# Two preactivated convolutions: statistics of three images on ScalarE, group sums on quadrants, one float32 image fewer

### What is the reference?

```python
def gn(v, G=16, eps=1e-5):
    g = v.reshape(B, G, C // G, H, W)
    m, s = g.mean((2, 3, 4), keepdims=True), g.var((2, 3, 4), keepdims=True)
    return ((g - m) / sqrt(s + eps)).reshape(v.shape)

def conv0(v, w, b):    # by FFT: pad v and w to 256x256, multiply, transform back
    sp = ifft2(einsum("bihw,oihw->bohw", fft2(pad(v)), fft2(pad(w)))).real
    return sp[:, :, 64:192, 64:192] + b

def conv1(v, w, b):    # 3x3, stride 1, padding 1
    return conv(v, w) + b

x = x + conv0(gn(x), w0, b0)
x = x + conv1(gn(x), w1, b1)
```

### What does the change do?

- The statistics of the source of images 1 to 3 no longer come from `bn_stats`. ScalarE goes over three rectangles of the image twice, as they are and squared, and accumulates both sums (`source_sums`); GpSimd makes triples of count, mean and rest from them (`triples`), which the aggregation on VectorE reads in place of the eleven results.
- A group sum after image 1 is done in two halves of two 64x64 products, first on the diagonal quadrants, later on the others, which add to the first.
- The product with `ones` and the square root are gone. VectorE finds the largest second moment with a transpose and a reduction, and a shift halves the exponent.
- `EARLY` goes from 1 to 2: image 1's small chains and the clearing of its edges run on VectorE.
- `WHOLE` goes from (3, 1) to (2, 1): image 2's first convolution has float16 operands.
- The parameters of the ordering are others, so the order on every engine is another.

```diff
...
@@ -43,6 +47,9 @@
 STATS = [(0, 12, 0, REG, 0), (12, 11, 0, REG, 1), (23, 11, 0, REG, 1),
          (0, 12, REG, SIDE - REG, 0), (12, 11, REG, SIDE - REG, 1), (23, 11, REG, SIDE - REG, 1),
          (34, 7, 0, SIDE, 2), (41, 7, 0, SIDE, 2), (48, 6, 0, SIDE, 3), (54, 6, 0, SIDE, 3), (60, 5, 0, SIDE, 3)]
+
+SUMMED = (1, 2, 3)
+RECTS = [(34, 31, 0, SIDE), (0, 34, REG, SIDE - REG), (0, 34, 0, REG)]
 XB = 5
 BANKS = 7
 PRODUCTS = ("hh", "hl", "lh")
@@ -63,20 +70,21 @@
 
 LAG = 2
 
-WHOLE = (3, 1)
-
-EARLY = 1
-
-FIRST, MARGIN = 43.35, 653.7
-STRETCH = (2.73, 2.73, 0.7)
-SOONER = (-11.4, -9.22)
-PATIENCE, RANK = 0.13, 0.15
+WHOLE = (2, 1)
+
+EARLY = 2
+
+FIRST, MARGIN = 31.17, 834.49
+STRETCH = (2.4, 2.02, 1.27)
+SOONER = (4.84, -5.32)
+PATIENCE, RANK = 0.2, 0.96
+SUM_TIME = 200.0
 COLUMN, ROUND, REST, DRAIN, HOP = 5 / 12, 5.7, 400.0, 300.0, 100.0
-TIME = dict(region=455, src=455, copy=dict(dve=220, act=172), power=155, rstat=700, add=610, evict=775, bound=690, pad1=720, wscale=690,
+TIME = dict(region=455, src=455, copy=dict(dve=220, act=172), power=600, rstat=700, add=610, evict=775, bound=690, pad1=720, wscale=690,
             scale=960, whi=715, wlo=(760, 3400), clear=540, edges=dict(dve=270, pool=540), chain=3100, sums=900, guard=2100, fold=3300,
-            mom=dict(dve=(330, 910), pool=(900, 1600)), means=dict(dve=(160, 350), pool=(400, 560)), var=520, pow=750, mend=650)
+            mom=dict(dve=(330, 910), pool=(900, 1600)), means=dict(dve=(160, 350), pool=(400, 560)), var=520, pow=750, mend=650, sum=370, triples=1300)
 TIME["pass"] = dict(dve=(200, 0.56), act=(278, 0.84))
-LEAD = 875.36
+LEAD = 678.27
 
 
 def shifts_of(n, images):
...
@@ -184,12 +198,19 @@
         on = "dve" if n < EARLY else "pool"
         for q, (r0, r1) in enumerate(PIECES):
             item(n, ("load", n, q), "dma", (95 if n == 0 else 80) * (r1 - r0), *(read(n - XB) if n >= XB else []))
-        for k, (r0, rows, c0, cols, q) in enumerate(STATS):
+        if n in SUMMED:
+            for r, (r0, rows, _, cols) in enumerate(RECTS):
+                item(n, ("sum", n, r), "act", 2 * TIME["sum"] + 2 * 0.84 * rows * cols, *[("load", n, q) for q in ((0, 1) if r0 == 0 else (2, 3))])
+            item(n, ("triples", n), "pool", TIME["triples"], *[("sum", n, r) for r in range(len(RECTS))], ("rects",),
+                 *after(("triples",), n, SUMMED[0]))
+        for k, (r0, rows, c0, cols, q) in enumerate(STATS if n not in SUMMED else []):
             item(n, ("stat", n, k), "dve", 150 + 1.04 * rows * cols, ("load", n, q))
-        item(n, ("src", n), "dve", TIME["src"], *[("stat", n, k) for k in range(len(STATS))], *after(("src",), n))
+        item(n, ("src", n), "dve", TIME["src"], *([("triples", n)] if n in SUMMED else [("stat", n, k) for k in range(len(STATS))]),
+             *after(("src",), n))
         for p, (_, rows) in enumerate(parts_of(n)):
             if whole(0, n):
-                item(n, ("op0", n, p), "dve", one_pass("dve", rows * REG) + TIME["edges"]["dve"], ("means", 0, n), ("rstd", 0, n))
+                item(n, ("op0", n, p), "dve", one_pass("dve", rows * REG) + TIME["edges"]["dve"], ("means", 0, n), ("rstd", 0, n),
+                     *([("op0", n, p - 1)] if p else []))
                 continue
             before = [] if whole(0, n - 1) else [("lo0", n - 1, len(parts_of(n - 1)) - 1)]
             item(n, ("d0", n, p), "act", one_pass("act", rows * REG), ("means", 0, n), *before)
@@ -207,20 +228,20 @@
         if whole(1, n):
             item(n, ("fold", n), "dve", 350, ("rstd", 1, n), ("base",), ("small",))
         else:
-            item(n, ("top", n), "act", 300, ("copy", 1, n))
-            item(n, ("power", n), "dve", TIME["power"], ("top", n), *after(("power",), n, WHOLE[1]))
+            item(n, ("power", n), "dve", TIME["power"], ("copy", 1, n), *after(("power",), n, WHOLE[1]))
             item(n, ("guard", n), "pool", TIME["guard"], ("power", n), ("wlo", 1), *after(("fold",), n),
                  *([("done1", n - 2)] if n - 2 >= WHOLE[1] else []))
             item(n, ("wscale", n), "dve", TIME["wscale"], ("guard", n))
             item(n, ("fold", n), "pool", TIME["fold"], ("wscale", n), ("rstd", 1, n))
         for p, (r0, rows) in enumerate(pieces_of(n)):
             if whole(1, n):
-                item(n, ("op1", n, p), "dve", one_pass("dve", rows * SIDE), ("pad1", n), ("rstd", 1, n))
+                item(n, ("op1", n, p), "dve", one_pass("dve", rows * SIDE), ("pad1", n), ("rstd", 1, n),
+                     *([("op1", n, p - 1)] if p else []))
                 continue
             item(n, ("d1", n, p), "act", one_pass("act", rows * SIDE), ("pad1", n))
-            item(n, ("hi1", n, p), "act", one_pass("act", rows * SIDE), ("d1", n, p), ("rstd", 1, n),
+            item(n, ("hi1", n, p), "act", one_pass("act", rows * SIDE), ("d1", n, p), ("rstd", 1, n), *([("hi1", n, p - 1)] if p else []),
                  *([("done1", n - 2)] if n - 2 >= WHOLE[1] else []))
-            item(n, ("lo1", n, p), "dve", 200 + 1.045 * rows * SIDE, ("hi1", n, p))
+            item(n, ("lo1", n, p), "dve", 200 + 1.045 * rows * SIDE, ("hi1", n, p), *([("lo1", n, p - 1)] if p else []))
         for k in range(CH1):
             item(n, ("evict", n, k), "act", TIME["evict"], ("job", n, 1, k))
             if k % 2:
@@ -334,9 +355,13 @@
                 free[on] = start + time
                 order[on].append(name)
             elif on == "pe":
+                what, *args = name
                 rounds.append((start, -1, name, 0))
-                what, *args = name
-                reader = ("scale", *args) if what == "wsum" else ("top" if args[0] and not whole(1, args[1]) else "copy", *args[1 if args[0] and not whole(1, args[1]) else 0:])
+                if by_halves(name):
+                    rounds.append((start + REST, -1, name, 1))
+                for d in range(2):
+                    sets[d] = max(sets[d], start) + SUM_TIME
+                reader = ("scale" if what == "wsum" else "copy", *args)
             if name[0] in ("evict", "add"):
                 banks.append((start + time + HOP, finished[name[1], int(name[0] == "evict"), name[2]][1]))
             continue
...
@@ -599,7 +630,11 @@
 
             def aggregate(n, kind):
                 settle()
-                nc.vector.bn_aggr(mvs[kind][n][:], bn[n % XB][:].rearrange("p k s -> p (k s)")).then_inc(aggregated[kind], 1)
+                of = bn[n % XB][:].rearrange("p k s -> p (k s)")
+                if n in SUMMED:
+                    dve.wait_ge(tripled, SUMMED.index(n) + 1)
+                    of = of[:, 6 * N0:6 * N0 + 9] if kind == 0 else of[:, 0:6 * N0 + 6]
+                nc.vector.bn_aggr(mvs[kind][n][:], of).then_inc(aggregated[kind], 1)
 
             def source_moments(n):
                 aggregate(n, 0)
@@ -633,7 +668,7 @@
                 aggregate(n, 1)
 
             def copy(kind, n):
-                dve.wait_ge(sums[kind], n + 1)
+                dve.wait_ge(sums[kind], 2 * n + 2)
                 nc.vector.tensor_scalar(grouped[kind][n][:], psg[:, 2 * kind:2 * kind + 2], PAD_K, None,
                                         ALU.mult).then_inc(copied[kind], 1)
 
@@ -678,9 +713,13 @@
                                                ALU.add).then_inc(folded, 1)
 
             def power_of_two(n):
-                dve.wait_ge(topped, n + 1 - WHOLE[1])
-                nc.vector.tensor_scalar(power[n][:].bitcast(I32), top[n][:].bitcast(I32), EXPONENT, None,
+
+                dve.wait_ge(copied[1], n + 1)
+                step(nc.vector.transpose(spread[:], grouped[1][n][:, 1:2].to_broadcast([P, Q])))
+                step(nc.vector.tensor_reduce(most[:], spread[:], AXIS.X, ALU.max))
+                nc.vector.tensor_scalar(power[n][:].bitcast(I32), most[:].bitcast(I32), 1, EXPONENT, ALU.logical_shift_right,
                                         ALU.bitwise_and).then_inc(power_ready, 1)
+                dve.wait_ge(power_ready, n + 1 - WHOLE[1])
 
             def low0(n, p):
                 r0, rows = parts_of(n)[p]
@@ -733,14 +772,20 @@
         def _(act):
             def copy(kind, n):
 
-                act.wait_ge(sums[kind], n + 1)
+                act.wait_ge(sums[kind], 2 * n + 2)
                 nc.scalar.activation(grouped[kind][n][:], psg[:, 2 * kind:2 * kind + 2], ACT.Identity,
                                      scale=PAD_K).then_inc(copied[kind], 1)
 
-            def top_of(n):
-
-                act.wait_ge(copied[1], n + 1)
-                nc.scalar.activation(top[n][:], psg[:, 4:5], ACT.Sqrt, scale=4.0 * PAD_K).then_inc(topped, 1)
+            def source_sums(n, r):
+
+                r0, rows, c0, cols = RECTS[r]
+                for q in ((0, 1) if r0 == 0 else (2, 3)):
+                    act.wait_ge(x_in[n % XB][q], 16 * (n // XB + 1))
+                if n - 2 in SUMMED:
+                    act.wait_ge(summed, 2 * len(RECTS) * (SUMMED.index(n - 2) + 1))
```

(80 more changed lines are left out.)

### Where does the old version spend its time?

One profiled execution on the slowest core, in us unless ns is written; L12 is line 12 of the kernel. 1 busy time (PEld: TensorE's weight loads), 2 busy tenths in 40 slices (PEclk: granted clock), 3 DMA queues, 4 the chain that ended last, 5 costly groups with the idle time before them and its releaser, 6 DMA issues.

```text
span 213.6 us, 7498 instructions
## 1 busy us (share of the span) xinstructions
PE 206.9 (97%) x3099; PEld 126.3 (59%) x3099; DVE 141.4 (66%) x300; ACT 123.8 (58%) x156; POOL 99.6 (47%) x332
## 2 busy tenths in 40 slices
PE   7999999999999999999999999999999999999991
PEld 2445447535533776675656787776677785555550
DVE  2887889959997698968888878453774664162000
ACT  2001000033178956968897578878896887797322
POOL 6012401353873474758785775187637634600000
PEclk9999999999999999999999999999999999999998
DMA  6989990004032788860694433721360436436337
GB/s 232 412 302 387 403 392 22 0 2 101 0 103 49 277 277 284 315 211 6 249 311 114 159 75 98 199 61 47 101 201 0 103 101 199 101 98 199 101 98 196
DMA packets 12369, 35.18 MB, mean 165 GB/s; under 512 B 2288, under 2 KB 2544, under 8 KB 12336
## 3 DMA queue, kind: packets, MB, share of 16 engines
q1 hardware_dynamic: 12336, 34.71, 50.3%
HBM read 17.93 MB, written 16.78 MB: 162 GB/s over the span
## 4 chain that ended last, share of the span: by engine, by line
PE 86%; SPq 5%; issue 3%; DMA 3%; ACTq 0%; POOL 0%; ACT 0%
PE acc L1017 81%; DMA x<-x 3%; PE acc L953 2%; SPq L514 2%; PE psg L940 2%; SPq L531 1%; PE psg L942 1%; ACTq L384 0%; SPq L543 0%; PE psg L949 0%; SPq L541 0%; SPq L532 0%; SPq L540 0%; SPq L533 0%; SPq L539 0%
## 5 line engine op out<-in xcount | busy, mean ns | idle before, releaser
L1017 PE MATMUL acc<-lo,w_hi 64*64 64x512 f16 x672 | 79.3, 379 | 0.0
L1017 PE MATMUL acc<-hi,w_hi 64*64 64x512 f16 x672 | 77.6, 379 | 0.0
L1017 PE MATMUL acc<-hi,w_lo 64*64 64x512 f16 x672 | 77.0, 379 | 0.0
L787 ACT ACTIVATE stage<-acc,out_bias,unscale 128x512 f32<-128x512 f32 x56 | 42.1, 772 | 23.5 <-PE acc L1017 23.3
L706 DVE SCALAR_TENSOR_TENSOR lo<-x,rstd,hi 128x1040 f16<-128x1040 f32 (+1 forms) x28 | 36.5, 1307 | 22.2 <-ACT hi L773 22.1
L598 DVE BATCH_NORM_STATS2 bn<-x 128x6 f32<-128x374 f32 (+6 forms) x88 | 43.5, 546 | 5.4 <-DMA x<-x 5.1
L1017 PEld LDWEIGHTS acc<-hi,w_hi 64*64 64x64 f16 x672 | 33.5, 107 | 11.8
L1017 PEld LDWEIGHTS acc<-lo,w_hi 64*64 64x64 f16 x672 | 33.7, 107 | 11.4
L1017 PEld LDWEIGHTS acc<-hi,w_lo 64*64 64x64 f16 x672 | 33.1, 107 | 11.8
L1017 PE MATMUL acc<-hl,w_hi 64*64 64x374 f16 (+1 forms) x360 | 38.1, 328 | 0.0
L765 ACT ACTIVATE x<-x,neg_mean 128x1040 f32<-128x1040 f32 (+1 forms) x28 | 32.5, 1169 | 4.1 <-DVE x L700 4.1
(11 more groups left out here) (119 smaller groups left out, 210.9 us busy)
## 6 DMA issues: line engine op xcount, KB each, us to landing
out<-stage SPq DMA_DIRECT2D x39, 256.0 KB, 3.1
x<-x SPq DMA_DIRECT2D x8, 715.0 KB, 7.2
x<-x SPq DMA_DIRECT2D x8, 552.5 KB, 9.3
x<-x SPq DMA_DIRECT2D x8, 455.0 KB, 8.0
out<-stage SPq DMA_DIRECT2D x7, 512.0 KB, 2.6
x<-x SPq DMA_DIRECT2D x8, 390.0 KB, 5.3
out<-stage SPq DMA_DIRECT2D x22, 128.0 KB, 2.4
w_base<-w SPq DMA_DIRECT2D x1, 256.0 KB, 9.3
```

The source lines that it names most:

```text
L787: nc.scalar.activation(to, acc[:, bank, :], ACT.Identity, bias=out_bias[n][:, 0:1], scale=unscale1[n][:, 0:1]).then_inc(evicted, 1)
L1017: mm = nc.tensor.matmul(acc[H * j:H * j + H, turn.bank, 0:rows * cols].rearrange("p (y x) -> p y x", x=cols), w[lanes, col:col + H], rhs[l ...
```

### What were the times without the change?

| what | value |
|---|---|
| median of 3 runs | 215.45 us (215.18 to 215.84) |
| profiled execution: its time | 215.36 us |
| profiled execution: its span | 213.6 us |
| TensorE busy | 206.9 us (97%), 3099 matmuls |
| VectorE busy | 141.4 us (66%) |
| ScalarE busy | 123.8 us (58%) |
| GpSimd busy | 99.6 us (47%) |
| granted TensorE clock | 0.996 |

### What was predicted before the run?

TensorE, busy 97% of the span and never waiting after 32.2 us, was taken to set the end. 215.45 - 2.0 - 1.7 - 1.5 - 0.3 gave about 210.0 us, range 206.5 to 214.0.

### Did it help?

Faster: a run takes 1.3% less time than it did.

The changed kernel takes 212.48 us (median of 4 executions, 212.28 to 213.2) against 215.5 us in the same comparison: ratio 0.9872, 95% interval 0.9846 to 0.9898. That is 3.0 us less, inside the range and on the side that was forecast, with 2.5 us less gain than the forecast's 210.0 us.

A forecast was written before the change was run, and what follows sets the result against it.

The forecast's parts named there:

- the products with `ones`: On TensorE: seven extra products, each adding 0.24 to 0.36 us behind a group sum, are gone, saving about 2.0 us.
- The terms of the work: Work removed from TensorE's unbroken stretch: 2.0 us for products with `ones`, 1.7 for image 2's float16 products, 1.5 for halved sums.
- the halves: Twelve TensorE group sums of 0.38 us hold two quadrants instead of four while the others work, saving an estimated 1.5 us.
- image 2's float16 form: Image 2's first convolution on TensorE falls from 6.9 us in float32 to 5.6 in float16: at least 1.3, say 1.7.
- the bound of 71 ns a matmul: Image 2's 108 float16 matmuls take at most 71 ns each (1.14 us by 16), times 374/512 columns, 5.6 us.
- The step on the start: Before TensorE's unbroken stretch: moving statistics from VectorE to ScalarE is a wash for image 1, with 0.3 us gain counted.
- The feared way to slower: Image 1's late ScalarE sums grow TensorE's hole by 6 us and image 2 stalls it again: 217 us; slower 0.11.
- the freed chain: Image 0's chain, without statistics between its steps, opens the second convolution 2 to 3 us earlier, helping only after the hole.

### Why was the prediction right in direction and 2.5 us too low?

The main cause of the 3.0 us is less work on TensorE, some 6 us by the traces, more than half of which was lost again in new waits and a longer tail behind TensorE. Most of the work lies in the group sums: with whole sums and the products with `ones` put back, and nothing else, the kernel took 215.77 us, the time of before and 3.3 us more than the changed kernel; 2.6 us of these lie behind the start of image 0's second layer, and the rest is a later start that the edit does not touch.

- **The terms of the work held.** The forecast gave the products with `ones` 2.0 us, the halves 1.5 and image 2's float16 form 1.7, 5.2 in all. Undone one by one they cost the kernel 2.04, 1.25 and about 2.05 us (the last 2.7 by the medians, with a lower clock in some executions), 5.3 in all, each known to about half a microsecond. By the traces TensorE's work from image 0's second layer to the last matmul is 6.2 us shorter, of which 0.6 has only moved ahead of that layer. The float16 term was low because the bound of 71 ns a matmul came from a row of 16 (73.69 us, 1.14 us long) that includes the last one's run-out; the next 16 start 0.87 us later, at 74.56 us, which is 55 ns each. Of the halves, the Trainium skill, "TensorEngine Tiling (Array Packing)", Key Properties, says that a change of the tiling mode drains TensorE. The run with twelve 128x128 sums among 64x64 products fits that, at about 0.1 us each; it does not show the drain itself.
- **The step on the start failed, though its number nearly fitted.** The forecast called the start a wash, because it read a row of VectorE at 21.80 us as the landing of image 1's last piece, and so took ScalarE's sums of image 1 to be late. That row was a statistic of image 2, which VectorE did ahead of the aggregation for image 1. In the kernel after ScalarE has all of image 1's sums by 20.0 us, as its timeline shows:

```profile
18.82 1.09 ACT L787 ACTIVATE lo<-x 128x1054 bf16<-128x1054 f32 x1
19.82 0.18 ACT L787 ACTIVATION_READ_ACCUMULATOR lo<-x 128x1 f32 x1
```

  The feared way to slower, with image 1's sums so late that TensorE's hole of zero products before image 1's first convolution grows by 6 us, did not come: the hole is as long as before and ends at 29.84 us instead of 32.20. Image 0's first chain, rid of eight statistics between its steps, starts the first convolution 2.26 us sooner (15.57 against 17.83 us; the five other profiled executions with this chain lie between 14.78 and 15.97). The forecast missed that: it named the freed chain only for opening image 0's second layer, and as of use only once the hole ends. Putting the eight statistics back cost the start 2.34 us but the kernel only 0.3 us. The new order had given the lead away: VectorE waited 2.71 us for a piece of image 4 with image 0's normalisation behind it, and image 0's second layer started 0.7 us sooner than before (36.48 against 37.14 us). With that one statistic moved, the kernel took 210.44 us, 2.0 us less. That the forecast's gain of 0.3 us at the start is near the 0.7 left is luck: a lead that it did not see met a wait that it did not see.
- **New waits were left out.** The forecast had TensorE work on without a pause after the start. It now reaches four group sums before their moments (the operations that turn an image's statistics into what the sum adds up) are ready, and waits 2.8 us in all; with four sums moved 0.9 to 1.7 us back in its order the kernel took 211.36 us, 1.1 us less. The longest wait, 1.39 us before 110.28 us, ends with GpSimd's moments, here in its timeline, with VectorE's in the second fence:

```profile
106.97 0.19 POOL L495 TENSOR_TENSOR square<-mvs,shift 128x1 f32<-128x1 f32 x1 [2.56 <-issue]
107.24 1.10 POOL L496 TENSOR_TENSOR square<-square,mvs 128x1 f32<-128x1 f32 x1
108.42 0.19 POOL L497 TENSOR_TENSOR mvs<-mvs,shift_sq 128x1 f32<-128x1 f32 x1
108.69 1.26 POOL L498 TENSOR_TENSOR mvs<-mvs,shift 128x1 f32<-128x1 f32 x1
110.03 0.19 POOL L499 TENSOR_TENSOR mvs<-mvs,square 128x1 f32<-128x1 f32 x1
```

```profile
107.06 1.23 DVE L745 SCALAR_TENSOR_TENSOR lo<-x,rstd,hi 128x1040 f16<-128x1040 f32 x1
108.21 0.49 DVE L629 BATCH_NORM_STATS2 bn<-x 128x6 f32<-128x325 f32 x1
108.62 1.29 DVE L745 SCALAR_TENSOR_TENSOR lo<-x,rstd,hi 128x1040 f16<-128x1040 f32 x1
```

  Two of five operations on one column take 1.10 and 1.26 us in place of 0.19, and each ends within 0.05 us of a long VectorE operation with two inputs from SBUF (108.34 and 108.29, 109.95 and 109.91). The ordering allowed 1.6 us for these moments; they took 3.25. The Trainium skill, "SBUF — State Buffer", section "SBUF: two separate sides", has GpSimd and such a VectorE operation take turns at one pair of ports, each for a whole instruction; these rows agree. No run took the overlap away, so that it caused the wait is read from the trace alone. Such long operations are not new: nine of the operations on moments take over 1 us in the trace before, eight in the one after. But three chains of five now hold two each, where none did, and TensorE's waits before 87.95, 110.28 and 172.39 us (0.17, 1.39 and 0.79 us) follow these three. Ahead of the wait of 0.48 us before 134.42 us all five take 0.19 us, so that one has another cause, which no run shows.
- **The tail was left out.** The forecast had no term for what follows TensorE's last matmul. From there to the end of the span it was 4.7 us and is 5.6; it is 5.5 to 5.8 us in all six runs made from the changed kernel, so it comes with the change. No run shows why.

By the two traces the last matmul ended 4.0 us earlier: 0.7 us from what was left of the start and 6.2 us from less work, less 2.8 us of new waits. The tail grew by 0.9 us, and the span fell by 3.1 us. The 6.2 us is what the other figures leave; the runs that undid the work give 5.3 us, and 0.6 has moved ahead.

### What carries over to other kernels?

Where one engine sets the end, sum what the change takes from its work, then look for waits that the faster engine will run into: here it met 2.8 us of new waits against 6.2 us of work saved. Where the order of an engine's work is planned from estimates, an operation that waits for a transfer should not stand ahead of urgent work: one statistic there cost 2.0 us, most of what the earlier start had won. And before a wait for a transfer is given to an image, count the operations of that engine up to it; one row taken for the wrong image turned a gain at the start into a supposed delay.

### What did the hardware show that was not expected?

- A group sum over 2 columns on the whole 128x128 array, amid products on 64x64 quadrants, costs about 0.10 us more than the same sum in two halves (twelve of them, 1.25 us by the medians, 1.0 by the traces). A second product of the whole array right behind it, over 1 column, costs another 0.2 to 0.3 us (seven, 1.6 us by the traces and 2.04 by the medians).
- With image 2 in float32 again, the profiled execution had a granted clock of 0.50 (1.2 GHz) for over 3 us, after TensorE had worked only 0.88 us of 2.8. At the first group sum behind that it was 2.03 us behind the changed kernel, 51.15 against 49.12 us. The changed kernel worked 1.99 us of the same 2.8, and its trace has no drop.
- One-column operations of GpSimd that take 0.19 us elsewhere take over 1 us, in the kernel before as well as after, where they meet a long VectorE operation with two inputs: 1.10 and 1.26 us in the two rows above, ending within 0.05 us of it, and 1.09 us in the kernel before from 114.67 us on, ending at 115.77 us against 115.72.
- Every sum that ScalarE accumulates is followed by a reading of 0.18 us, 18 of them in the three images.
